# Four transformer blocks on eight cores: residual added by TensorE, masks by VectorE, norm rows handed on by tile

## The chip, the cores and the metric

One Trainium2 chip, all eight NeuronCores, one launch. Each core computes 128 rows of the output. The metric is the device time in microseconds of the slowest core. TensorE is PE here, VectorE is DVE, ScalarE is ACT, GpSimd is POOL, SyncE is SP.

## The reference, cut to what matters

```python
x = x + fp8_product(layernorm(x), ctx)              # "fp8"
x = x + bitlinear_ffn(layernorm(x), w1, w2, w3)     # "ffn0"
x = x + attention(layernorm(x), ctx, mask)          # "attn1": 1 head, additive mask
x = x + moe(layernorm(x), 8 experts, top 2)         # "moe1"
x = x + mla_attention(layernorm(x), ctx, seg)       # "attn2": 16 heads, window mask
x = x + moe(layernorm(x), 32 experts, threshold)    # "moe2"
x = x + token_experts(layernorm(x), 4 experts)      # "moe3"
y = rmsnorm(layernorm(x)) * w_ln1                   # "ln3", then "attn3": 16 heads, causal
h = layernorm(x) + causal_attention(y)
out = x + h + moe(rmsnorm(h) * w_ln2, 8 experts)    # "moe4"
```
Shapes: x is (4, 256, 256), float32. A masked score becomes -1e30 before the softmax.

## The kernel before

A core holds 256 rows of one batch as two tiles of 128 rows (`NT` = 2) by 256 columns, its own rows first, and computes all of them up to `moe3`; the last block is for its own tile alone. Each engine runs a program written out by hand, in order, and engines wait for each other on counting semaphores. Stages follow one another, since each needs the row statistics of the last.

**The seam between two stages.** The stage before leaves its output in one PSUM bank (bank 7, both tiles, in `residual(name, t)`), summed there by TensorE. `add_x` (L1375) adds the residual stream `x` from SBUF in place, one `tensor_tensor` a tile (L1379). `norm_stats` (L1331) takes the statistics of both tiles (L1334, L1337, L1347), GpSimd raises them to -0.5 (L431), and `normed` (L1349) writes `xn`, one instruction a tile (L1365), and counts `xn_ready` up once, behind the last tile. Then three engines go on. TensorE transposes the four 128x128 blocks (L848, `turn_xn`, by column half, then tile) behind `idle_products` (L855): products of zeros, 512 columns wide, into a bank nobody reads; their numbers stand in the table `IDLE`. ACT copies the summed rows back to `x` (L554, `save_x`) and then the second half of the transposes (L548); DVE copies the first half (L1393).

**Opening of the output bank.** In every mixture of experts (`moe_matmuls`, L1024) the bank is cleared by one product of a row of ones with zeros (L1068), after which all down products (L1054) accumulate. `moe1` and `moe2` first run 4 and 6 gate/up chunks (L1040), turn the routing weights (L872) and spread them (L884); `moe3` runs one chunk, spreads, clears, and then runs two more. Attention 2 clears the bank in its sixth turn (L1170), attention 3 before its first output (L1249).

**First attention** (36 to 61 us). TensorE: output of ffn0 (L943), products of attention 2's weights (L970), `kvT` (L978), transposes of `xn`, scores (L988) with the mask as a product (L989), more weight products, transposes of the probabilities (L994), output (L1003), weight products again (L970 x16), key parts (L1010), 6 idle products, transposes of the next `xn`, router (L1020). DVE: adds both tiles (L1547), statistics, `xn`, the row maxima (L1565), eight small weight instructions (L1572 to L1579), three larger ones (to L1584), the window mask of attention 2 (L1586, L1588, twice), four small ones (L1592, L1594), and the addition of both tiles (L1600).

**Attention 2** (107 to 160 us) runs in eight turns of four heads (`QUADS`). A turn on TensorE: each head's scores are three products (L1131) and a fourth, `negid16` by `out01`, that adds -1e30 where the mask leaves out (L1133). DVE: one `tensor_reduce` over 128x1024 for four row maxima (L1793), one `tensor_scalar` that scales and negates them (L1796), the reciprocal of the sums of the turn before (L1801) and the division of its 128x1024 exponentials (L1805); ACT takes the exponentials (L727). Scores of turn i+1 wait for the division of turn i-1. **Attention 3** has four such turns: scores L1215, mask product L1216, maxima L1865 and L1868, division L1875.

Of the kernel before, what the change touches and what calls it, by code (L numbers as in the profile page):

```python
# [53 lines left out]
for m in MOES.values():  # L54
# [28 lines left out]
NORMED = {n: i for i, n in enumerate(n for n in NORM if n != "ln3")}  # L83
TURNED = {n: i for i, n in enumerate(n for n in NORMED if n not in ("fp8", "ffn0"))}
# [8 lines left out]
IDLE = {"context": (6, 8), "ffn0": (6, 18), "turn0": (7, 6), "moe1": (1, 6), "attn2": (3, 16), "moe2": (3, 16), "moe3": (3, 16), "attn3": (3, 22),  # L93
        "moe4": (3, 12)}
# [45 lines left out]
def build(nc, a, out):  # L140
    ctx = ExitStack()
    with ctx:
# [47 lines left out]
        negid16 = sb("negid16", [P, P], BF16)  # L190
# [108 lines left out]
        mxq, nmx, esum, ersum = (sb(n, [P, 2, 4]) for n in ("mxq", "nmx", "esum", "ersum"))  # L299
# [222 lines left out]
        def _(act):  # L522
# [27 lines left out]
            def save_x(name, tiles=NT):  # L550

                act.wait_ge(sem("xn_ready"), NORMED["attn3" if name == "ln3" else name] + 1)
                for t in range(tiles):
                    ins = A.copy(x[:, t, :], residual(name, t))  # L554
                ins.then_inc(sem("x_saved"), 1)
# [164 lines left out]
            for i in range(QUADS + 3):  # L720
                if SHARE_FROM <= i - 2 < QUADS:
                    move_turned2(i - 2)
                if i < QUADS:
                    act.wait_ge(sem("attn_max_ready"), i + 1)
                    for h in range(4):
                        score = head_scores(i, h)
                        ins = A.activation(score, score, ACT.Exp, bias=nmx[:, i % 2, h:h + 1], scale=SCALE2,  # L727
# [62 lines left out]
            def exp3(i):  # L790
                act.wait_ge(sem("attn_max_ready"), QUADS + i + 1)
                for h in range(4):
                    hh = 4 * i + h
                    score = head_scores(i, h)
                    ins = A.activation(score, score, ACT.Exp, bias=nmx[:, i % 2, h:h + 1], scale=SCALE3,
# [24 lines left out]

            move_xnT("moe4", 1)
# [19 lines left out]
        def _(pe):  # L841
            def turn_xn(name, tiles=NT):


                pe.wait_ge(sem("xn_ready"), NORMED[name] + 1)
                for k in range(KD):
                    for t in range(tiles):
                        ins = pe.transpose(ps[:, 6 - k, t * P:(t + 1) * P], xn[:, t, k * P:(k + 1) * P], ident[:, :])  # L848
                    ins.then_inc(sem("xn_turned"), 1)

            def idle_products(name):

                bank, n = IDLE[name]
                for _ in range(n):
                    pe.matmul(ps[:, bank, :], ident16[:, :], zero16[:, :], start=True, stop=True)  # L855

# [123 lines left out]

            turn_xn("attn1")
# [31 lines left out]
            def router(name, w, E_, tiles=NT):  # L1013

                wait_xnT(name)
                if name in SAVED:
                    pe.wait_ge(sem("x_saved"), SAVED[name] + 1)
                for t in range(tiles):
# [5 lines left out]
            def moe_matmuls(name):  # L1024
# [43 lines left out]
                pe.matmul(ps[:, 7, :], ones16[:, :], zero16[0:1, :], start=True, stop=False, skip_group_check=True)  # L1068
# [49 lines left out]
            for i in range(QUADS + 4):  # L1118
                if i < QUADS:
# [6 lines left out]
                    for h in range(4):  # L1126
# [3 lines left out]
                        for j, (q, k) in enumerate(((q_hi, KT_hi), (q_hi, KT_lo), (q_lo, KT_hi))):  # L1130
                            pe.matmul(o, q[:, (2 * g + h // 2) % 4, h % 2, tt * P:(tt + 1) * P], k[:, :],  # L1131
                                      start=(j == 0), stop=False)
                        ins = pe.matmul(o, negid16[:, :], out01[:, tt, :], start=False, stop=True)  # L1133
# [34 lines left out]
                if i == Y_FROM:  # L1168
                    pe.wait_ge(sem("q_fill_read"), len(DVE_FILLS))
                    pe.matmul(ps[:, 7, :], ones16[:, :], zero16[0:1, :], start=True, stop=False, skip_group_check=True)  # L1170
# [38 lines left out]
            def scores3(i):  # L1209
# [3 lines left out]
                for h in range(4):  # L1213
                    o = head_scores(i, h)
                    pe.matmul(o, q3[i % 2][:, h, :], k3[i % 2], start=True, stop=False)  # L1215
                    ins = pe.matmul(o, negid16[:, :], causal01[:, :], start=False, stop=True)  # L1216
# [25 lines left out]
            def outputs3(p):  # L1242
# [3 lines left out]
                if p == 0:  # L1246

                    pe.wait_ge(sem("attn3_k_moved"), QUADS3)
                    pe.matmul(ps[:, 7, 0:D], ones16[:, :], zero16[0:1, 0:D], start=True, stop=False, skip_group_check=True)  # L1249
# [77 lines left out]
        def _(dve):  # L1327
# [3 lines left out]
            def norm_stats(name, src, square=False, tiles=range(NT)):  # L1331
# [8 lines left out]
                if square:  # L1340
                    ch.do(V.tensor_tensor(rtmp[:, some], mv[:, some, 0], mv[:, some, 0], ALU.mult))
                    ch.sync()
                    ch.do(V.tensor_tensor(rtmp[:, some], rtmp[:, some], mv[:, some, 1], ALU.add))
                    ch.sync()
                    V.tensor_scalar(rtmp[:, some], rtmp[:, some], LN_EPS, None, ALU.add).then_inc(sem("var_ready"), 1)
# [3 lines left out]
            def normed(name, one, tiles=range(NT)):  # L1349
                dve.wait_ge(sem("rstd_ready"), NORM[name] + 1)  # L1350
                for t in tiles:
                    last = one(t)
                    if t < tiles.stop - 1:
                        ch.do(last)
# [685 lines left out]
```

## Time and profile before

| | |
|---|---|
| median of 3 runs | 336.0 us (335.37 to 336.85) |
| the profiled execution's own time | 335.87 us |
| its span, first to last instruction, slowest core (core 6) | 334.1 us |
| spans of the eight cores | 329.2 to 334.1 us |
| mean granted TensorE clock of the cores | 0.964 to 0.979 |
| busy on core 6: PE, DVE, ACT, POOL | 85%, 60%, 53%, 44% |

The time is the span of the slowest core and 1.8 us around it. The engines' shares are averages over stages with different limits, and the sections below go by stage.

### The profile page before, as it was taken

The numbers are of one execution on the slowest core, as the hardware profiler recorded it, in microseconds if no ns is written. First come the engines' busy times: TensorE is split into PE (matmuls) and PEld (weight loads), VectorE is DVE, ScalarE is ACT, GpSimd is POOL, SyncE is SP. The second block draws the span as 40 slices with busy tenths as digits, with TensorE's granted clock in tenths as the row PEclk, the third lists the DMA queues.
The fourth block names the chain that finished last, engine by engine and source line by source line (L and its number), as shares of the span: only waits on it lengthen the run. The fifth ranks groups of instructions, "written<-read, shape, count | busy, mean of one in ns | idle before, by whom it ended". The sixth has DMA issues, their size and how long they took to land.

```text
span 334.1 us, 5199 instructions; the slowest of 8 cores (329.2 to 334.1 us)
## 1 busy us (share of the span) xinstructions
PE 285.4 (85%) x1827; PEld 224.2 (67%) x1834; DVE 200.6 (60%) x446; ACT 175.6 (53%) x429; POOL 146.7 (44%) x141
## 2 busy tenths in 40 slices
PE   1196979879987698999887999998888997899996
PEld 0143636769956576766586999985765765478885
DVE  5689647647648757673645865564786875441211
ACT  1586645666214545755594666632643743176651
POOL 2010001688305432604178898841817500069970
PEclk9999976999999879999999999999999996999999
DMA  7999800146940000000126464356065000578400
GB/s 180 241 287 345 300 29 0 49 150 192 200 185 0 0 0 2 2 2 0 50 88 195 143 184 147 115 171 206 2 218 162 0 1 2 162 233 274 180 2 16
DMA packets 13564, 39.36 MB, mean 118 GB/s; under 512 B 2603, under 2 KB 4139, under 8 KB 13323
## 3 DMA queue, kind: packets, MB, share of 16 engines
q1 hardware_dynamic: 13539, 39.04, 38.7%
q8 instruction: 15, 0.25, 0.3%
q14 instruction: 10, 0.08, 0.1%
HBM read 38.90 MB, written 0.13 MB: 117 GB/s over the span
## 4 chain that ended last, share of the span: by engine, by line
PE 61%; DVE 23%; ACT 4%; issue 4%; POOL 4%; DMA 3%; SPq 1%; DVEq 0%
PE ps L1040 13%; PE ps L1054 8%; PE ps L1291 7%; PE ps L1307 4%; PE ps L1131 4%; DMA big<-in_w3T 3%; PE ps L1176 2%; DVE mxq L1793 2%; PE ps L1215 2%; PE ps L1239 2%; POOL rstd L431 2%; PE ps L1165 2%; POOL rounded L437 2%; DVE stats L1334 2%; PE ps L884 2%
## 5 line engine op out<-in xcount | busy, mean ns | idle before, releaser
L437 POOL TENSOR_TENSOR rounded<-raw,rounded 128x512 fp32r<-128x512 f32 (+1 forms) x43 | 50.9, 1185 | 38.1 <-ACT rounded L531 38.1
L1040 PE MATMUL ps<-x_hi,rounded 128*128 128x256 f32 x312 | 51.9, 288 | 1.9 <-POOL rounded L437 1.4
L431 POOL TENSOR_TENSOR rstd<-rtmp,neghalf 128x2 f32<-128x2 f32 (+1 forms) x10 | 7.4, 739 | 98.1 <-DVE rtmp L1347 72.3
L1040 PEld LDWEIGHTS ps<-x_hi,rounded 128*128 128x128 f32 x312 | 42.6, 191 | 3.7 <-issue 1.6
L1054 PE MATMUL ps<-rounded 128*128 128x256 f32 x258 | 38.0, 287 | 3.5 <-DVE rounded L1717 3.5
L1054 PEld LDWEIGHTS ps<-rounded 128*128 128x128 f32 x258 | 33.6, 191 | 5.4 <-issue 2.4
L674 ACT ACTIVATE big<-ps 128x256 f32<-128x256 f32 x43 | 16.6, 387 | 31.9 <-PE ps L1040 31.7
L443 POOL TENSOR_TENSOR rounded<-raw,rounded 128x256 fp32r<-128x256 f32 x43 | 31.8, 738 | 3.1 <-ACT rounded L537 3.1
L1040 PE MATMUL ps<-x_lo,rounded 128*128 128x256 f32 x156 | 31.5, 283 | 0.0
L855 PE MATMUL ps<-zero,ident 128*128 128x512 bf16 x113 | 27.7, 398 | 0.5 <-issue 0.2
L1709 DVE TENSOR_TENSOR ps<-ps,big 128x512 f32<-128x512 f32 (+1 forms) x22 | 15.0, 681 | 20.6 <-PE ps L884 13.2
L531 ACT CAST rounded<-raw 128x512 fp32r<-128x512 f32 (+1 forms) x43 | 25.4, 596 | 0.0
L1040 PEld LDWEIGHTS ps<-x_lo,rounded 128*128 128x128 f32 x156 | 24.3, 191 | 0.1
L513 POOL TENSOR_TENSOR rounded<-big,rounded 128x1024 fp32r<-128x1024 f32 x10 | 23.5, 2374 | 1.4 <-ACT rounded L763 1.4
L1131 PE MATMUL ps<-KT_hi,rounded 128*128 128x256 f32 x64 | 17.9, 341 | 6.5 <-DVE big L1805 4.3
L1927 DVE SCALAR_TENSOR_TENSOR small<-ps,cw,small 128x256 f32<-128x256 f32 x16 | 7.7, 484 | 26.1 <-ACT small L829 26.1
L1717 DVE CAST rounded<-ps 128x512 fp32r<-128x512 f32 (+1 forms) x22 | 14.9, 679 | 13.4 <-PE ps L1054 13.0
L1291 PE MATMUL ps<-rounded,x_hi 128*128 128x512 f32 x64 | 22.2, 431 | 0.0
L727 ACT ACTIVATE ps<-ps,nmx 128x256 f32<-128x256 f32 x32 | 14.3, 446 | 13.8 <-DVE nmx L1796 13.8
L855 PEld LDWEIGHTS ps<-zero,ident 128*128 128x128 bf16 x120 | 11.9, 103 | 14.0 <-issue 2.2
L1131 PEld LDWEIGHTS ps<-KT_hi,rounded 128*128 128x128 f32 x64 | 13.0, 204 | 9.4 <-DVE big L1805 6.6
L537 ACT CAST rounded<-raw 128x256 fp32r<-128x256 f32 x43 | 18.1, 421 | 0.0
(312 smaller groups left out, 629.9 us busy)
## 6 DMA issues: line engine op xcount, KB each, us to landing
raw<-in_moe_w SPq DMA_DIRECT2D x35, 384.0 KB, 3.6
big<-in_moe_w SPq DMA_DIRECT2D x10, 768.0 KB, 8.0
raw<-in_moe_w SPq DMA_DIRECT2D x6, 768.0 KB, 7.0
big<-in_Wo SPq DMA_DIRECT2D x1, 2048.0 KB, 15.3
raw<-in_moe_w SPq DMA_DIRECT2D x8, 256.0 KB, 2.7
big<-in_WuqT SPq DMA_DIRECT2D x1, 768.0 KB, 12.5
big<-in_w1T SPq DMA_DIRECT2D x1, 704.0 KB, 6.9
big<-in_w3T SPq DMA_DIRECT2D x1, 704.0 KB, 10.3
```

The lines of the kernel that those rows point to most:

```text
L437: G.tensor_tensor(gate_lo[n % GATE_SLOTS][:, 0:width], raw[:, n % RAW, 0:width], gate_hi[n % GATE_SLOTS][:, 0:width].bitcast(F32), ALU.sub ...
L443: G.tensor_tensor(down_lo[n % DOWN_SLOTS], raw[:, n % RAW, gate_width(n):chunk_width(n)], down_hi[n % DOWN_SLOTS].bitcast(F32), ALU.subtra ...
L513: G.tensor_tensor(gu4_lo[u % SPLIT4], unit_parts(u)[0], gu4_hi[u % SPLIT4].bitcast(F32), ALU.subtract).then_inc(sem("gu4_split"), 1)
L531: A.copy(gate_hi[n % GATE_SLOTS][:, 0:width], raw[:, n % RAW, 0:width]).then_inc(sem("gate_hi_made"), 1)
L537: A.copy(down_hi[n % DOWN_SLOTS], raw[:, n % RAW, gate_width(n):chunk_width(n)]).then_inc(sem("down_hi_made"), 1)
L674: A.activation(kept_sg[:, c % KEPT, :], ps[:, bank, 0:T], ACT.Silu)
L855: pe.matmul(ps[:, bank, :], ident16[:, :], zero16[:, :], start=True, stop=True)
L1040: ins = pe.matmul(ps[:, c % GU_BANKS, j * T:(j + 1) * T], w[j][:, k, :], v[:, k, :], start=(i == 0), stop=(i == len(passes) - 1))
L1054: ins = pe.matmul(ps[:, 7, t * D:(t + 1) * D], h[i % 2][:, at:at + P], w, start=False, stop=False, skip_group_check=True)
L1131: pe.matmul(o, q[:, (2 * g + h // 2) % 4, h % 2, tt * P:(tt + 1) * P], k[:, :], start=(j == 0), stop=False)
L1291: ins = pe.matmul(ps[:, u % SLOT_BANKS4, :], v[:, k, 0:P], w[u % SPLIT4][:, k, :], start=(i == 0), stop=(i == len(passes) - 1))
L1709: V.tensor_tensor(prod, prod, kept_sg[:, kept, :].rearrange("p c t -> p (c t)"), ALU.mult).then_inc(sem("v_made"), 1)
```

## The change

1. **Residual.** `residual_first` takes the place of the clearing product in `moe1`, `moe2`, `moe3`, attention 2 and attention 3: the clearing product, and then a float32 product of the identity with each tile of the stream. `add_x` and the addition of `xl` ahead of `moe4` are gone. ACT saves `xl` from the bank, and the router of `moe4` waits for that.
2. **Rows handed on by tile.** `xn_ready` counts tiles; `turn_xn` goes by tile, then column half. After ffn0 and after attention 1 each tile is added and its statistics taken before the next tile is waited for. `IDLE` falls from 16 to 11 in three stages, from 22 to 17 in attention 3, from 12 to 9 in `moe4`.
3. **Masks.** The mask products and `negid16` are gone. `out01` and `causal01` hold 0 or -1e30, and `masked` makes, for each head, one `tensor_tensor_reduce`: (score + mask) * -scale back into the bank, with the minimum of the row as the bias of the exponential, whose scale is now -1.
4. **First attention.** Five idle products ahead of its transposes. DVE makes the small weight parts ahead of the row maxima, and the window mask (now six instructions) in `moe1`, behind the routing.
5. The mean square ahead of `moe4` takes two small instructions in place of three.

```diff
+XN_TILES = {n: NT * i for n, i in NORMED.items()}
-IDLE = {"context": (6, 8), "ffn0": (6, 18), "turn0": (7, 6), "moe1": (1, 6), "attn2": (3, 16), "moe2": (3, 16), "moe3": (3, 16), "attn3": (3, 22),
-        "moe4": (3, 12)}
+IDLE = {"context": (6, 8), "ffn0": (6, 18), "turn0": (7, 6), "attn1": (1, 5), "moe1": (1, 6), "attn2": (3, 11), "moe2": (3, 11), "moe3": (3, 11), "attn3": (3, 17),
+        "moe4": (3, 9)}
...
+            act.wait_ge(sem("xn_ready"), XN_ALL["moe4"])
+            A.copy(xl[:, 0, :], ps[:, 7, 0:D]).then_inc(sem("xl_saved"), 1)
...
-                pe.wait_ge(sem("xn_ready"), NORMED[name] + 1)
-                for k in range(KD):
-                    for t in range(tiles):
+                for t in range(tiles):
+                    pe.wait_ge(sem("xn_ready"), XN_TILES[name] + t + 1)
+                    for k in range(KD):
                         ins = pe.transpose(ps[:, 6 - k, t * P:(t + 1) * P], xn[:, t, k * P:(k + 1) * P], ident[:, :])
...
+            def residual_first(stream, tiles):
+                pe.matmul(ps[:, 7, 0:tiles * D], ones16[:, :], zero16[0:1, 0:tiles * D], start=True, stop=False,
+                          skip_group_check=True)
+                for t in range(tiles):
+                    pe.matmul(ps[:, 7, t * D:(t + 1) * D], ident[:, :], stream[:, t, :], start=False, stop=False,
+                              skip_group_check=True)
...
+            idle_products("attn1")
             turn_xn("attn1")
...
-                pe.matmul(ps[:, 7, :], ones16[:, :], zero16[0:1, :], start=True, stop=False, skip_group_check=True)
+                residual_first(x, NT)
...
-                        ins = pe.matmul(o, negid16[:, :], out01[:, tt, :], start=False, stop=True)
...
-                    ins = pe.matmul(o, negid16[:, :], causal01[:, :], start=False, stop=True)
...
-            def add_x(name):
-                wait_saved(name)
-                for t in range(NT):
-                    ch.do(V.tensor_tensor(residual(name, t), residual(name, t), x[:, t, :], ALU.add))
-                ch.sync()
...
+            def masked(i, left_out, scale):
+                for h in range(4):
+                    score = head_scores(i, h)
+                    ins = V.tensor_tensor_reduce(out=score, in0=score, in1=left_out, scale=-scale, scalar=-3.0 * NEG, op0=ALU.add,
+                                                 op1=ALU.min, accum_out=nmx[:, i % 2, h:h + 1])
+                    if h < 3:
+                        ch.do(ins)
+                ch.sync()
+                ins.then_inc(sem("attn_max_ready"), 1)
...
-                    ch.do(V.tensor_reduce(mxq[:, i % 2, :].rearrange("p (a h) -> p a h", a=2),
-                                          ps[:, b:b + 2, :].rearrange("p a (h s) -> p a h s", h=2), AX.X, ALU.max))
-                    ch.sync()
-                    V.tensor_scalar(nmx[:, i % 2, :], mxq[:, i % 2, :], -SCALE2, None, ALU.mult
-                                    ).then_inc(sem("attn_max_ready"), 1)
+                    masked(i, out01[:, i % 2, :], SCALE2)
```

How instructions move, at three places (names left of the arrow are what is written). First DVE, one turn of attention 2, before and in the change:

```order
L1793 TENSOR_REDUCE mxq<-ps 128x4
L1796 TENSOR_SCALAR nmx<-mxq 128x4
L1801 RECIPROCAL ersum<-esum 128x4
L1805 TENSOR_TENSOR big<-ps,ersum 128x1024
L1757 TENSOR_TENSOR big<-ps,qcos 128x512
```
```order
L1739 ISA ps,nmx<-ps,out 128x256
L1739 ISA nmx 128x1
L1739 ISA ps,nmx<-ps,out 128x256
L1739 ISA nmx 128x1
L1739 ISA ps,nmx<-ps,out 128x256
L1739 ISA nmx 128x1
L1739 ISA ps,nmx<-ps,out 128x256
L1739 ISA nmx 128x1
L1804 RECIPROCAL ersum<-esum 128x4
L1808 TENSOR_TENSOR big<-ps,ersum 128x1024
L1765 TENSOR_TENSOR big<-ps,qcos 128x512
```
Two instructions ahead of the reciprocal have become eight: a pass over 128x256 and a read of its accumulator, for each head.

Second TensorE, the opening of the output bank in `moe1`, before and in the change:

```order
L872 MATMUL ps<-ident,cw_parts 128x128 x2
L884 MATMUL ps<-cwT,owner 128x256 x6
L1068 MATMUL ps<-zero,ones 128x512
L1040 MATMUL ps<-x_hi,rounded 128x256 x4
L1040 MATMUL ps<-x_lo,rounded 128x256 x2
```
```order
L884 MATMUL ps<-ident,cw_parts 128x128 x2
L896 MATMUL ps<-cwT,owner 128x256 x6
L863 MATMUL ps<-zero,ones 128x512
L866 MATMUL ps<-x_res,ident 128x256 x2
L1055 MATMUL ps<-x_hi,rounded 128x256 x4
L1055 MATMUL ps<-x_lo,rounded 128x256 x2
```
Two float32 products are new; the same pair stands in `moe2`, `moe3` and attention 2, and one such product in attention 3.

Third DVE in `moe1`, from the end of the routing to the first hidden values, in the change:

```order
L1624 TENSOR_TENSOR cw_parts<-ps,cw_parts 128x2x8
L1723 TENSOR_SCALAR tmp<-kidx,segf 128x256
L1725 SCALAR_TENSOR_TENSOR tmp<-kidx,segl,tmp 128x256
L1727 TENSOR_SCALAR out<-tmp 128x256
L1723 TENSOR_SCALAR tmp<-kidx,segf 128x256
L1725 SCALAR_TENSOR_TENSOR tmp<-kidx,segl,tmp 128x256
L1727 TENSOR_SCALAR out<-tmp 128x256
L1700 TENSOR_TENSOR ps<-ps,big 128x512
```
Before, L1633 was followed at once by L1709 (the L1700 of this row), and the mask stood in the first attention.

## Rows read from the trace of the kernel before

**Rows 1.** The page: shares of the chain that ended last, by engine.
```profile
PE 61%; DVE 23%; ACT 4%; issue 4%; POOL 4%; DMA 3%; SPq 1%; DVEq 0%
```
**Rows 2.** Spans and mean granted clock of two cores.
```profile
core 6: 334.1 us, clock 0.964
core 7: 331.9 us, clock 0.974
```
**Rows 3.** Timeline of core 6, first attention: start, us, engine, line, [idle before <-releaser].
```profile
41.75 0.69 POOL L431 TENSOR_TENSOR rstd<-rtmp,neghalf 128x2 f32<-128x2 f32 x1 [19.38 <-DVE rtmp L1347]
...
43.52 0.66 PE L848 MATMUL ps<-ident,xn 128*128 128x128 f32 x4 [1.67 <-DVE xn L1365]
...
51.93 3.78 PE L1003 MATMUL ps<-ctx_sb,small 128*128 128x256 f32 x8
...
61.15 1.03 PE L1020 MATMUL ps<-router,xnT 128*128 128x8 f32 x8 [0.62 <-ACT xnT L548]
```
**Rows 4.** The same stretch on core 4, whose clock stayed at 1.00 there.
```profile
41.12 0.69 POOL L431 TENSOR_TENSOR rstd<-rtmp,neghalf 128x2 f32<-128x2 f32 x1 [19.90 <-DVE rtmp L1347]
...
48.83 1.99 PE L1003 MATMUL ps<-ctx_sb,small 128*128 128x256 f32 x8 [0.20 <-ACT small L651]
...
52.20 0.89 DVE L1600 SCALAR_TENSOR_TENSOR ps<-ps,rs,x_res 128x256 f32<-128x256 f32 x2
...
53.70 1.47 PE L855 MATMUL ps<-zero,ident 128*128 128x512 bf16 x6
...
56.21 0.66 PE L848 MATMUL ps<-ident,xn 128*128 128x128 f32 x4 [1.05 <-DVE xn L1365]
...
57.72 1.03 PE L1020 MATMUL ps<-router,xnT 128*128 128x8 f32 x8 [0.85 <-DVE xnT L1393]
```
**Rows 5.** Timeline of core 6, seam from moe1 to attention 2.
```profile
91.05 0.77 DVE L1379 TENSOR_TENSOR ps<-ps,x_res 128x256 f32<-128x256 f32 x2 [0.67 <-PE ps L1054]
...
91.85 0.76 DVE L1334 BATCH_NORM_STATS2 stats<-ps 128x6 f32<-128x256 f32 x2
...
94.93 0.65 ACT L554 COPY x_res<-ps 128x256 f32<-128x256 f32 x2 [6.70 <-DVE xn L1365]
94.95 0.66 PE L848 MATMUL ps<-ident,xn 128*128 128x128 f32 x4 [0.47 <-DVE xn L1365]
```
**Rows 6.** Timeline of core 6: opening of moe1's bank, and six float32 products (two records each).
```profile
70.59 0.83 PE L884 MATMUL ps<-cwT,owner 128*128 128x256 bf16 x6 [1.71 <-ACT cwT L565]
71.02 0.70 DVE L1709 TENSOR_TENSOR ps<-ps,big 128x512 f32<-128x512 f32 x1 [6.20 <-PE ps L884]
...
99.46 2.75 PE L1107 MATMUL ps<-qcT,absorbed 96*128 96x256 f32 x12
```
**Rows 7.** Chain of waits of core 6, one turn of attention 2: start, us, what.
```profile
124.69 1.23 DVE mxq L1793
...
125.95 1.19 DVE nmx L1796
...
127.26 1.24 DVE big L1805
...
129.16 0.12 PE ps L1133
```
**Rows 8.** Instructions of tile nmx on core 6: duration ns min/median/max, first and last start.
```profile
L727 ACT ACTIVATION_READ_ACCUMULATOR ps<-ps,nmx x32: 191/203/216, 110.2 to 150.4; 128x1 f32 x32
...
L1796 DVE TENSOR_SCALAR nmx<-mxq x8: 169/360/1208, 109.3 to 148.5; 128x4 f32<-128x4 f32 x8
```
**Rows 9.** Timeline of core 6: GpSimd in attention 2, DVE in attention 3 and ahead of moe4.
```profile
124.61 2.50 POOL L498 TENSOR_TENSOR rounded<-big,rounded 128x512 fp32r<-128x512 f32 x2 [3.86 <-ACT rounded L700]
...
261.63 1.86 DVE L1868 TENSOR_SCALAR nmx<-mxq 128x4 f32<-128x4 f32 x1
...
286.80 0.42 DVE L1906 TENSOR_TENSOR xl<-ps,xl 128x256 f32<-128x256 f32 x1 [3.25 <-PE ps L1261]
...
288.13 0.16 DVE L1343 TENSOR_TENSOR rtmp<-rtmp,mv 128x1 f32<-128x1 f32 x1
```

## What the change will do to the time

> **What bounds the kernel now.** I read the spans of the cores first, then the chain of waits, then the timeline stage by stage, and last single lines. By the chain, TensorE holds 61% and DVE 23% of the span [rows 1]: in the experts TensorE runs without gaps, and at the seams between stages and in the attentions the chain goes through DVE, one instruction behind the other. So an edit counts at a seam by what it takes from DVE, in the experts by what it gives to TensorE, and in the attentions by the loop of both. The spans differ by core [rows 2] with the granted clock, and the time is that of the slowest. The largest single difference is the first attention. From GpSimd's power instruction to the router, core 6 needs 61.15 - 41.75 = 19.4 us [rows 3], core 4 needs 57.72 - 41.12 = 16.6 [rows 4]. The same four output products take 3.78 us on core 6 and 1.99 on core 4, TensorE's 1.2 and 2.4 GHz; before the fall TensorE had been idle for 1.67 us ahead of the transposes (its row L848) [rows 3]. Six of the eight cores lose something there.
>
> **Part by part, for a core at the high clock.**
>
> *First seam.* The statistics of tile 0 no longer stand behind the addition of tile 1: half of the pair that takes 0.76 us [rows 5], **-0.4**. The five new idle products take 5 x 0.21 us (six end within 1.47, with about 0.2 of drain [rows 4]) and lie in the idle 1.67, so they cost nothing; without that idle they would cost 1.1.
>
> *End of the first attention.* On core 4 the output products end at 50.82, but DVE adds only at 52.20 [rows 4], since it is still making masks. Four passes over 128x256 leave (at least 0.385 each by the pair L1379 [rows 5], so 1.5) and the small weight parts go ahead. DVE is then ready at 50.7, adds the second tile at 50.85 and has its statistics at 51.7, 2.2 us before the 53.9 (52.20 + 0.89 + 0.76 and two gaps) of now. The transposes start at 56.21; TensorE's own idle products end at about 55.0, and they become what is late: 1.2 us gained. The copies that follow no longer stand behind DVE's two key products, another 0.2. I take **-1.4** (bounds -0.5 and -2.2).
>
> *Residual on TensorE.* Six float32 products of 256 columns take 2.75 us [rows 6], so 0.46 each. Nine are added: **+4.1**. In moe3 they stand ahead of gate/up chunks that ACT and DVE wait for, in moe1 and moe2 ahead of chunks in a stage where TensorE is the bound, so I hide none. Bounds: 3.0, if a wait of TensorE swallows a third, and 8.5, if all run at the low clock, where a product took 3.78 / 4 = 0.95 [rows 3].
>
> *Additions gone.* Four seams lose 0.77 us and a gap of 0.03 each (row L1379) [rows 5], the seam to moe4 loses 0.42 and one small instruction of 0.16 with its gaps [rows 9]: 3.2 + 0.45 + 0.2, **-3.85**. Nothing hides them: TensorE ends, DVE starts. So the residual as such is about even, 4.1 against 3.85. The shorter `IDLE` entries cost nothing, as 5 x 0.21 is about what the wait loses with the addition and with the hand-over by tile.
>
> *By tile.* TensorE transposes tile 0 while DVE normalises tile 1, which ends the transposes about 0.25 us sooner. But ACT starts its save with the last row and is busy for 0.65 us, as long as the transposes take now, 0.66 [rows 5], and only then copies its half. So ACT is late next, and the five seams gain 0.04 each: **-0.2**.
>
> *Masks in attention 2.* A turn has four mask products fewer, 0.12 each on the chain [rows 7]: -0.48. DVE has four passes with four accumulator reads in place of 1.23 and a small one, about 1.35 in all. The trace shows no such pass. Below, a plain one of this size takes 0.385 [rows 5]; above, ACT's read adds 0.20 [rows 8], so 0.59. I take 0.50 a head, nearer to a pass with a short read, as DVE's small instructions cost little: 2.0 us a turn, +0.65. Six turns have DVE in the loop: 6 x (0.65 - 0.48) = +1.0. The first two turns also lose their mask products ahead of the loop, -0.7; the sixth is TensorE's, -0.5. And a stall goes. L1796 takes 0.17 us at its shortest and 1.21 at its longest [rows 8], and the long one of 125.95 ends at 127.14 where GpSimd's pair of 124.61 ends, 127.11 [rows 7, 9]. It waits for GpSimd. Of the five long ones two stand on the chain, 0.65 and 1.02: -1.7. The new passes read one operand from PSUM, like L1805, whose eight never stretch. Together **-1.9** (from -4.1 at 0.385 to +0.3 at 0.59).
>
> *Masks in attention 3.* Here the same small instruction takes 1.86 [rows 9]. Two turns run ahead of the first division, and TensorE's queue is there as long as DVE's: eight mask products go, -0.9, and 0.4 from the later turns: **-1.3**.
>
> Against the count of passes stands a rule: the Trainium skill (VectorE: DVE Perf Modes, on the TRN2 errata) says that the latency of SBUF operands is paid for each instruction, so that one large tile pays it once and small ones each time; its fit (N + 151) / 0.96 ns gives 0.42 us for 256 elements. With that in place of 0.50 a turn would take 1.7 us, eight turns 2.5 less, and the time would be 326.
>
> **Sum.** -0.4 - 1.4 + 4.1 - 3.85 - 0.2 - 1.9 - 1.3 = **-4.95**. If the idle products hold the clock in the first attention, core 6 gains 19.4 - 16.6 = 2.8 more and comes to 326.4; core 7, which had kept its clock there and lost 1.8 in moe1, comes to 331.9 - 4.95 = 327.0 and is the slowest. The profiled run was 335.87 for a span of 334.1, 1.8 around it: 328.8. The median of the runs, 336.0, is 0.1 above that run, within the scatter. I forecast **328.8 us**.
>
> **Rivals.**
> 1. *The clock falls in the first attention all the same.* For: transposes and two gaps follow the idle products. Against: the seam of [rows 5] has the same pattern behind its idle products and 0.47 us of idle, and stays at 2.4 GHz. Core 6 then keeps its 2.8 and, waiting for TensorE there, does not get the 1.4: 334.1 - 3.55 + 1.8 = 332.4. Chance 0.15.
> 2. *The window masks wait for GpSimd in moe1.* Their passes have their operands in SBUF, and GpSimd is at work there. DVE is idle for 6.20 us [rows 6]; six instructions of 0.4 with a wait of up to 1.02 each take 8.5, so 2.3 more than there is, in front of the first hidden values: 331.1. Against: two long waits in a row need GpSimd without a gap. Chance 0.07. The Trainium skill (SBUF, "Who interferes with whom") has this as an exclusive lock on a port pair that a DVE instruction takes with two SBUF inputs or in a two-port mode; the stretched L1796 agrees with it.
> 3. *The pass with an accumulator is dear, and the kernel slower.* One mechanism: the chain holds eight turns of four passes. The 7.2 us of gain are used up at 0.9 a turn, so at 0.73 us a head. Were the pass to take two cycles an element, 0.385 + 0.27, and its read as long as ACT's, 0.20, a head would take 0.85, 0.35 more than I took: 8 x 4 x 0.35 = 11.2 more, 340. For: nothing in this trace bounds it. Against: every DVE pass of this size here takes one element a cycle. Chance 0.05.
> 4. *Starting earlier is not kept.* If the experts waited for weights and not for TensorE, the seams' gain would end in that wait and the nine products remain: about 335. Against: TensorE's chain through the experts has no DMA in it, of which the whole chain has 3% [rows 1]. Chance 0.05.
>
> **How the numbers follow.** The forecast has 0.68, its own range is 325 to 331: -3.7 to +2.9 for the head's price around it, cut since both ends are unlikely, and +1 to +2 for another core's fall of the clock. With rival 1 the range is 325.0 to 332.5. Half a per cent, 1.7 us, is about what a measurement of this kernel tells from no change. Faster by more (below 334.3): the forecast, rivals 1 and 2, 0.90. Within it: most of rival 4, 0.04. Slower: rival 3 and the rest, 0.06.
>
> **What would show it.** In the new profile: clock 1.00 between the first attention's transposes and its output products on all cores; rows of 0.40 to 0.45 us for the new pass and 0.06 to 0.2 for its read; no small DVE instruction over 0.3 us in attention 2; float32 products of the identity at 0.46; statistics starting 0.03 us after the last down product; the six mask instructions in moe1 done before the first product of weights and hidden values. Wrong would be: a head above 0.73 us, a core still at 1.2 GHz at 50 us, or seams as long as before.

## The result, and the profile after

The changed kernel takes 326.46 us (median of 4 runs, 324.7 to 328.26), beside 335.73 us for the kernel before: ratio 0.970, 95% interval 0.965 to 0.976. The forecast was 328.8 us. The direction and the range held, but the sum behind it did not: a core at the high clock gained 10.9 us, not 4.95, and the slowest core gave some of that back at the low clock. Some executions show a low clock on a whole die and take longer (up to 363 us for the kernel before), and the ratios leave them out. The profiled execution took 328.26 us for a span of 326.4. First the spans of three cores of the changed kernel, and its chain of waits by engine, beside [rows 1, 2].

```profile
core 2: 326.4 us, clock 0.958
...
core 5: 318.0 us, clock 0.995
...
core 7: 325.8 us, clock 0.958
```
```profile
PE 65%; DVE 18%; issue 4%; ACT 4%; POOL 4%; DMA 3%; SPq 1%; DVEq 0%
```

DVE's share of the chain fell from 23% to 18%. The slowest and the fastest core now differ by 8.4 us. Some 7.4 of them are the low clock in five stages; 1.1 is a later start of the first ones. So stages are compared on cores whose clock was the same in them. A stage is the time from one GpSimd power instruction to the next:

| stage, us | before | changed | difference | forecast |
|---|---|---|---|---|
| ffn0 to attn1 | 20.65 | 20.15 | -0.50 | -0.4 |
| attn1 to moe1 | 13.30 | 11.14 | -2.16 | } -1.3 |
| moe1 to attn2 | 35.40 | 35.93 | +0.53 | } for both |
| attn2 to moe2, clock 0.97 in both | 67.99 | 61.95 | -6.04 | -1.8 |
| moe2 to moe3 | 66.29 | 65.81 | -0.48 | +0.1 |
| moe3 to ln3 | 22.46 | 22.41 | -0.05 | +0.1 |
| ln3 to moe4 | 35.67 | 33.44 | -2.23 | -1.5 |

The forecasts are the terms of the prediction, each put in its stage. The rows of the table come from different cores, each at the high clock in its stage (attention 2 apart), and add up to -10.9. At a clock of 1.00 attention 2's stage takes 61.77 to 61.80 in the changed kernel; no core of the kernel before kept the clock there. The two cores compared fell at the same place, 21.5 to 21.8 us into the stage. The power instructions that bound this stage, core 3 of the kernel before and core 2 of the changed one:

```profile
93.95 0.70 POOL L431 TENSOR_TENSOR rstd<-rtmp,neghalf 128x2 f32<-128x2 f32 x1 [4.12 <-DVE rtmp L1347]
...
161.94 0.70 POOL L431 TENSOR_TENSOR rstd<-rtmp,neghalf 128x2 f32<-128x2 f32 x1 [2.54 <-DVE rtmp L1347]
```
```profile
91.48 0.70 POOL L432 TENSOR_TENSOR rstd<-rtmp,neghalf 128x2 f32<-128x2 f32 x1 [3.67 <-DVE rtmp L1359]
...
153.43 0.70 POOL L432 TENSOR_TENSOR rstd<-rtmp,neghalf 128x2 f32<-128x2 f32 x1 [1.74 <-DVE rtmp L1359]
```

**The end of the first attention.** Timeline of core 5 of the changed kernel (start, us, engine, line):

```profile
49.35 1.99 PE L1016 MATMUL ps<-ctx_sb,small 128*128 128x256 f32 x8 [0.19 <-ACT small L652]
50.58 0.49 DVE L1590 SCALAR_TENSOR_TENSOR ps<-ps,rs,x_res 128x256 f32<-128x256 f32 x1 [0.50 <-PE ps L1016]
51.11 0.43 DVE L1347 BATCH_NORM_STATS2 stats<-ps 128x6 f32<-128x256 f32 x1
51.46 0.48 DVE L1590 SCALAR_TENSOR_TENSOR ps<-ps,rs,x_res 128x256 f32<-128x256 f32 x1
...
54.22 1.47 PE L859 MATMUL ps<-zero,ident 128*128 128x512 bf16 x6
...
55.52 0.60 PE L851 MATMUL ps<-ident,xn 128*128 128x128 f32 x4
...
56.74 1.03 PE L1035 MATMUL ps<-router,xnT 128*128 128x8 f32 x8 [0.62 <-ACT xnT L549]
```

DVE is now idle for 0.50 us when the first output comes, and adds it while TensorE works on the second. In [rows 4] it came 1.4 us after both. From the power instruction (41.80) to the router it is 14.94 us, against 16.6. The clock is 1.00 here on all eight cores. TensorE's idle products have become what is late: DVE's rows are ready at 54.67, and the transposes wait until 55.52.

**A turn of attention 2.** The chain of waits of core 5 (start, us, what), to be set beside [rows 7]; below it the accumulator reads of tile `nmx`, beside [rows 8].

```profile
117.52 1.24 DVE big L1808
118.76 0.04 issue
118.80 1.72 PE ps L1146 x12
120.52 0.02 issue
120.54 0.05 DVE ps L1739
120.59 0.30 issue
120.89 0.14 DVE nmx L1739
121.03 0.32 DVE ps L1739
121.36 0.06 DVE nmx L1739
121.41 0.32 DVE ps L1739
```
```profile
L1739 DVE DVE_READ_ACCUMULATOR2_ANT nmx<- x48: 82/142/146, 103.5 to 262.4; 128x1 f32 x48
```

A head costs 0.32 + 0.06 = 0.38 us on the chain, four heads 1.5, where the row maximum and the small instruction had 1.34 at their shortest. The records say 0.43 to 0.47 for a pass and 0.08 to 0.15 for a read, but pass and read overlap. A whole turn takes 4.72 us, from 117.52 to the next division at 122.24. Nothing small is stretched any more.

**The sixth turn, and the opening of moe1's bank.** Timelines of core 5: first attention 2, then moe1.

```profile
128.33 2.50 POOL L499 TENSOR_TENSOR rounded<-big,rounded 128x512 fp32r<-128x512 f32 x2
...
130.83 0.45 PE L1146 MATMUL ps<-KT_hi,rounded 128*128 128x256 f32 x2
```
```profile
61.32 1.35 POOL L438 TENSOR_TENSOR rounded<-raw,rounded 128x512 fp32r<-128x512 f32 x1 [3.29 <-ACT rounded L532]
61.56 1.26 DVE L1723 TENSOR_SCALAR tmp<-kidx,segf 128x256 f32<-128x256 f32 x1
...
63.38 1.46 POOL L438 TENSOR_TENSOR rounded<-raw,rounded 128x512 fp32r<-128x512 f32 x1
63.73 1.26 DVE L1727 TENSOR_SCALAR out<-tmp 128x256 bf16<-128x256 f32 x1
...
66.73 0.70 DVE L1700 TENSOR_TENSOR ps<-ps,big 128x512 f32<-128x512 f32 x1 [1.75 <-PE ps L896]
67.01 0.39 PE L863 MATMUL ps<-zero,ones 1*128 1x512 bf16 x1
67.33 1.13 PE L866 MATMUL ps<-x_res,ident 128*128 128x256 f32 x4
68.11 0.82 PE L1055 MATMUL ps<-x_hi,rounded 128*128 128x256 f32 x4
```

TensorE's scores of the third head start at 130.83, when GpSimd's second subtraction ends (128.33 + 2.50). TensorE has had no gap before them either, with the residual products and the output projections of two turns (L1190) in this turn, so both are late together. The sixth turn takes 6.47 us where it had 5.30. In moe1, two of the six mask instructions run beside GpSimd and take 1.26 us; the first of each kind, begun while GpSimd was idle, took 0.34 and 0.29. They end at 65.0, and DVE still waits 1.75 us for TensorE. The two residual products take 68.11 - 67.33 = 0.78 us, 0.39 each.

### The profile page after: what moved, and what is told of

The parts are those of the page before. It is cut to its first block, busy times and chain, and to the rows that moved or that the text cites. A ratio compares the mean times of both kernels' runs of the same rounds, so it can differ in the third digit from the quotient of the medians.

```text
span 326.4 us, 5180 instructions; the slowest of 8 cores (318.0 to 326.4 us)
## 1 busy us (share of the span) xinstructions
PE 281.0 (86%) x1786; PEld 225.8 (69%) x1786; DVE 197.9 (61%) x510; ACT 175.5 (54%) x430; POOL 147.1 (45%) x141
## 4 chain that ended last, share of the span: by engine, by line
PE 65%; DVE 18%; issue 4%; ACT 4%; POOL 4%; DMA 3%; SPq 1%; DVEq 0%
PE ps L1055 14%; PE ps L1069 8%; PE ps L1304 7%; PE ps L1320 4%; PE ps L1146 4%; DMA big<-in_w3T 3%; PE ps L1229 2%; PE ps L1190 2%; PE ps L866 2%; PE ps L1252 2%; PE ps L1217 2%; DVE ps L1739 2%; PE ps L1164 2%; POOL rstd L432 2%; PE ps L896 2%
## 5 line engine op out<-in xcount | busy, mean ns | idle before, releaser
L1055 PE MATMUL ps<-x_hi,rounded 128*128 128x256 f32 x312 | 55.5, 303 | 1.4 <-POOL rounded L438 0.8
L1055 PEld LDWEIGHTS ps<-x_hi,rounded 128*128 128x128 f32 x312 | 46.2, 204 | 2.6 <-DVE x_hi L1394 0.8
L432 POOL TENSOR_TENSOR rstd<-rtmp,neghalf 128x2 f32<-128x2 f32 (+1 forms) x10 | 7.4, 739 | 89.6 <-DVE rtmp L1359 65.8
L1069 PEld LDWEIGHTS ps<-rounded 128*128 128x128 f32 x258 | 34.3, 195 | 5.2 <-issue 2.7
L675 ACT ACTIVATE big<-ps 128x256 f32<-128x256 f32 x43 | 16.6, 386 | 38.8 <-PE ps L1055 38.8
L1055 PE MATMUL ps<-x_lo,rounded 128*128 128x256 f32 x156 | 33.0, 294 | 0.0
L1700 DVE TENSOR_TENSOR ps<-ps,big 128x512 f32<-128x512 f32 (+1 forms) x22 | 15.0, 681 | 21.3 <-PE ps L896 11.2
L1055 PEld LDWEIGHTS ps<-x_lo,rounded 128*128 128x128 f32 x156 | 25.9, 204 | 0.1
L859 PE MATMUL ps<-zero,ident 128*128 128x512 bf16 x102 | 25.8, 404 | 0.0
L1146 PE MATMUL ps<-KT_hi,rounded 128*128 128x256 f32 x64 | 14.3, 303 | 5.0 <-DVE big L1808 2.7
L859 PEld LDWEIGHTS ps<-zero,ident 128*128 128x128 bf16 x102 | 10.1, 104 | 12.2 <-issue 2.9
L1739 DVE CUSTOM_DVE_ANT_0 ps<-ps,out 128x256 f32<-128x256 f32 x32 | 12.8, 454 | 8.1 <-PE ps L1146 8.0
```

The lines of the kernel that those rows point to most:

```text
L675: A.activation(kept_sg[:, c % KEPT, :], ps[:, bank, 0:T], ACT.Silu)
L1055: ins = pe.matmul(ps[:, c % GU_BANKS, j * T:(j + 1) * T], w[j][:, k, :], v[:, k, :], start=(i == 0), stop=(i == len(passes) - 1))
L1069: ins = pe.matmul(ps[:, 7, t * D:(t + 1) * D], h[i % 2][:, at:at + P], w, start=False, stop=False, skip_group_check=True)
L1146: ins = pe.matmul(o, q[:, (2 * g + h // 2) % 4, h % 2, tt * P:(tt + 1) * P], k[:, :], start=(j == 0), stop=(j == 2))
L1739: ins = V.tensor_tensor_reduce(out=score, in0=score, in1=left_out, scale=-scale, scalar=-3.0 * NEG, op0=ALU.add, op1=ALU.min, accum_out=nm ...
```

## Experiments

Ratios are to the kernel before as it ran beside each group, with the 95% interval: its median was 337.17 us beside runs 1 to 4, 336.68 beside runs 5 to 8 and 335.85 beside runs 9 and 10. Stage lengths come from each run's own trace.

**1. The changed kernel without the five idle products.**

```diff
-"attn1": (1, 5)
+"attn1": (1, 0)
```


> The changed kernel without the five idle products ahead of the first attention's transposes. Stages are measured from one GpSimd power instruction to the next. Theory (the idle products hold the clock): the wait of about 1.7 us ahead of the transposes is empty again, most cores fall to 1.2 GHz between 43 and 52 us, and the stage from attn1 to moe1, 11.14 us on every core of the changed kernel, takes 12.5 to 14 us there; 1 to 2.5 us more in all. Rival (the masks that left the stage shortened TensorE's other waits, and these held the clock): clock stays at 1.00 and the stage at 11.1 to 11.2; time as the changed kernel's.

Measured: 326.79 us, 0.972 (0.965 to 0.978). The clock is 1.00 on all eight cores, the stage 11.14 to 11.15 us. The theory fell: in this kernel the idle products do nothing. Its premise, a wait of 1.7 us, was wrong too. Timeline of core 0 of this run:

```profile
41.96 0.89 PE L851 MATMUL ps<-ident,xn 128*128 128x128 f32 x4 [0.89 <-DVE xn L1373]
```

The wait is 0.89 us, not 1.67: DVE now takes its statistics by tile and hands on the first tile's rows alone.

**2. The kernel before with the idle products alone.**

```diff
+            idle_products("attn1")
             turn_xn("attn1")
```


> The kernel before with only the five idle products ahead of the first attention's transposes added. Theory: the clock stays at 1.00 from attn1 to moe1 on all or nearly all cores, and the stage takes 13.3 us as on the two cores of the kernel before that kept their clock (14.7 to 15.9 on the others); 1 to 2.5 us off the slowest core, ratio 0.993 to 0.997. Rival: the fall comes from the later wait behind the scores while DVE makes masks; then it stays, and the ratio is 1.00.

Measured: 334.99 us, 0.996 (0.992 to 0.999). The stage is 13.30 to 13.31 us on all eight cores, none falls. Core 0:

```profile
43.39 0.66 PE L848 MATMUL ps<-ident,xn 128*128 128x128 f32 x4 [0.49 <-DVE xn L1366]
```

So either cure is enough in the traces kept: with a wait of 1.67 ahead of the transposes six of eight cores fell (four of eight in run 5, at the same wait), with 0.49 (here) or 0.89 (run 1) none. The gain in all was small; in the profiled execution four cores fell later, in moe1, where two did before.

**3. Masks of both attentions by TensorE again.**

```diff
-                    masked(i, out01[:, i % 2, :], SCALE2)
+                    ch.do(V.tensor_reduce(mxq[...], ps[...], AX.X, ALU.max))
+                    V.tensor_scalar(nmx[...], mxq[...], -SCALE2, None, ALU.mult)
```
with `negid16` by `out01` or `causal01` behind each head's scores on TensorE.

> The changed kernel with the masks of attentions 2 and 3 added by TensorE again (four mask products a turn, one row maximum over 128x1024 and one small scaling instruction), all else as changed. Theory (the masks gave some 5 to 6 us in attention 2: four passes at 0.38 a head, and the small instruction no longer waits for GpSimd): the stage from attn2 to moe2 goes from 61.8 to 67 us at the high clock, attn3 to moe4 with ln3 from 33.4 to 35.2, small instructions of 0.9 to 1.2 us are back in attention 2; 6 to 8 us slower in all, 333. Rival (my forecast: masks worth 1.9 and 1.3): attn2 63.7, attn3 34.7, 3.2 us slower, and the rest of the gain is elsewhere.

Measured: 334.04 us, 0.990 (0.984 to 0.995). Attention 2's stage takes 67.17 us at its shortest with a clock of 0.97, against 61.95 in the changed kernel; ln3 to moe4 takes 35.56 against 33.44. The small instruction is back (tile `nmx` of core 0):

```profile
L1745 DVE TENSOR_SCALAR nmx<-mxq x12: 170/172/1862, 104.8 to 270.5; 128x4 f32<-128x4 f32 x12
```

So the masks of the two attentions are worth 5.2 and 2.1 us, not 1.9 and 1.3. This is where most of the gain is.

**4. Residual by DVE again** at four seams; attention 3 keeps its product.

```diff
-                residual_first(x, NT)
+                pe.matmul(ps[:, 7, :], ones16[:, :], zero16[0:1, :], start=True, ...)
...
+            add_x("attn2")
             layernorm("attn2")
```


> The changed kernel with the residual stream of attn2, moe2, moe3 and ln3 added by DVE again (eight float32 products gone, four pairs of additions back, four more idle products at each of these seams); attention 3 keeps its one product. Theory (about even): a seam gets 0.80 longer, a stage's opening 0.78 shorter where TensorE is not waiting for DVE, so moe1 35.9 to 36.0, attn2 61.8, moe2 66.2 (part of the two products was hidden there), moe3 22.4; within 0.5% of the changed kernel, 325 to 328. Rival (the residual on TensorE is what moved attention 2 and the stages): 2 to 4 us slower, 329 or more.

Measured: 325.26 us, 0.967 (0.960 to 0.973), not to be told from the changed kernel. The stages tell more: moe1 36.29 (35.93 with products), attn2 62.57 (61.78), moe2 66.12 (65.81), moe3 22.33 (22.41). Over the four stages the additions cost 1.4 us more than the products. In attention 2 all of the 0.80 counts, as the sixth turn is as long without its two products (6.48) as with them (6.47). What it waits for stands in its timeline, core 0:

```profile
130.99 0.38 PE L1146 MATMUL ps<-KT_hi,rounded 128*128 128x256 f32 x1 [0.20 <-POOL rounded L499]
```

TensorE waits for GpSimd here, so GpSimd's chain hides the products there.

**5. The stretched instruction by itself:** the kernel before, the small instruction with an accumulator output.

```diff
-V.tensor_scalar(nmx[...], mxq[...], -SCALE2, None, ALU.mult
+V.tensor_scalar(nmx[...], mxq[...], -SCALE2, 0.0, ALU.mult, ALU.add, accum_out=spare[:, :]
```


> The kernel before, in which the small instruction that scales the four row maxima (SBUF to SBUF, 128x4) also writes an accumulator to a spare tile: same values, one accumulator read more. Theory (the Trainium skill, SBUF, section on who interferes with whom: the form of tensor_scalar that writes out its accumulator enters no two-port mode and takes no lock on the port pair of GpSimd): the four stretched instances of 0.93 to 1.27 us in attention 2 fall to about 0.17 with 0.06 to 0.14 for the read, the stage from attn2 to moe2 goes from 68.0 to 64.2 to 65 us, attention 3 loses up to 1 us; ratio 0.986 to 0.990. Rival (any small SBUF instruction waits for GpSimd, or the stretch is not on the chain): stage 68.0 to 68.5, ratio 1.00.

Measured: 335.17 us, 0.995 (0.990 to 0.999). Tile `nmx`, core 6:

```profile
L1797 DVE TENSOR_SCALAR_CACHE_REDUCE nmx<-mxq x8: 157/157/157, 105.9 to 142.9; 128x4 f32<-128x4 f32 x8
```

None of the eight is stretched, also where GpSimd is busy beside it. By the Trainium skill (SBUF — State Buffer, "Who interferes with whom") this form enters no two-port mode and takes no shared port; the run agrees, 0.157 us against up to 1.27. The stage falls from 68.0 to between 65.4 and 65.6 on six cores, less than expected: on core 3 of the kernel before the four stretches had 3.9 us together above 0.17 each, but the sixth turn now takes 6.36 for 5.30. Removing the last stretch, 1.03, gains nothing, since the scores then wait for GpSimd's subtractions. ln3 to moe4 falls from 35.67 to 35.10. The total missed the forecast of 0.986 to 0.990. In the profiled execution six of the eight cores fell in moe1 and again in moe2, which hides the gain there; that this explains the other executions is not shown.

**6. Scores handed on by bank:** DVE starts its first two heads while TensorE computes the last two.

```diff
+                        if h % 2:
+                            ins.then_inc(sem("attn_s_ready"), 1)
-                    ins.then_inc(sem("attn_s_ready"), 1)
```


> The changed kernel with TensorE's scores in attentions 2 and 3 handed to DVE by bank (two heads) in place of by turn (four heads). Theory (a turn of attention 2 is now within 0.26 us of TensorE's own work: scores 1.5, query products 0.9, transposes 1.0, outputs 1.1): a turn goes from 4.72 to 4.46 us, not to the 4.0 that DVE's earlier start of 0.7 alone would give; the stage from attn2 to moe2 60.0 to 60.8 in place of 61.8, attn3 to moe4 0.2 to 0.7 shorter than 33.44; ratio to the changed kernel 0.995 to 0.998. Rival (DVE is still the bound of the turn): 0.7 less in each of six turns, stage 57.5 to 58.

Measured: 320.97 us, 0.956 (0.952 to 0.960). The stage takes 59.15 us at a clock of 1.00, ln3 to moe4 32.67. Both are shorter than the theory had them, and the rival's 57.5 is not reached. Timeline of core 3: TensorE's first scores of three turns in a row, and DVE's first pass of one.

```profile
113.76 0.39 PE L1146 MATMUL ps<-KT_hi,rounded 128*128 128x256 f32 x1 [0.99 <-DVE big L1811]
...
118.15 0.39 PE L1146 MATMUL ps<-KT_hi,rounded 128*128 128x256 f32 x1
...
122.54 0.39 PE L1146 MATMUL ps<-KT_hi,rounded 128*128 128x256 f32 x1
```
```profile
114.78 0.43 DVE L1743 CUSTOM_DVE_ANT_0 ps<-ps,out 128x256 f32<-128x256 f32 x1 [0.48 <-PE ps L1146]
```

DVE waits 0.48 us in place of 1.20 for its first pass. Behind the first of these scores TensorE has no idle, and a turn with all its parts takes it 4.39 us, so my bound of 4.46 was near: it holds in the fourth turn (4.40). The third has no output products yet and takes DVE's 3.99. The sixth fell from 6.47 to 5.98. It is TensorE's, which works without a gap up to the third head's scores at 129.67; GpSimd's pair has ended by then (129.46).

**7. Products of zeros in TensorE's longest waits.**

```diff
                     turn_cw(name)
+                    fill_wait(7, 7)
                 for i in range(3):
                     spread_cw(name, i)
```
and likewise in attention 2, moe3 and attention 3.

> The changed kernel with products of zeros in TensorE's longest remaining waits: 7 before the routing weights are spread in moe1 and moe2 (wait of 1.71 us each), 10 in the first and 9 before the third turn of attention 2 (2.34 and 2.15), 12 narrow ones ahead of moe3's first down product (1.66), 3 or 5 narrow ones ahead of the outputs and projections of attention 3. They compute nothing. Theory (each fall to 1.2 GHz follows one of these waits, costs 1.5 to 2.3 us on its core, and a core has between none and five): clock 1.00 on all cores from moe1 to moe4, slowest core 318.5 to 320 us in place of 322.9 to 326.4, spread of the cores under 2 us, time 320 to 322. Rival (the falls come from elsewhere, or the products delay the chain as much): slowest core at 322 to 326, as before.

Measured: 322.93 us, 0.961 (0.957 to 0.965). Two cores of this run:

```profile
core 6: 319.7 us, clock 1.000
core 7: 321.2 us, clock 0.995
```

Time and slowest core are each some 1 us above the theory. Every core stays at 1.00 through moe1, attention 2 and moe3, where the changed kernel lost 1.5 to 1.6 us in moe1 on three cores, up to 2.7 in attention 2 on six and 1.5 in moe3 on five. The spread falls to 2.7 us. In moe2 three cores still fell, at a cost of 0.4 in place of 2.0. In attention 3 the zeros delay the chain: 34.53 for 33.44.

**8. Two parts undone:** transposes only behind both tiles, and the window mask back in the first attention.

```diff
-                for t in range(tiles):
-                    pe.wait_ge(sem("xn_ready"), XN_TILES[name] + t + 1)
+                pe.wait_ge(sem("xn_ready"), XN_TILES[name] + tiles)
```


> The changed kernel with two parts undone that lie in different stages: TensorE transposes only when both tiles are normalised, by column half (as in the kernel before), and the six window mask instructions stand in the first attention again. Theory: by tile was worth 0.04 at a seam, since ACT's save and copy are late next, so the stages from moe1, moe2 and moe3 change by under 0.1 us each (a seam's transposes start later by 0.1 and the copies with them); the masks in the first attention put 2.0 us of DVE work (6 instructions of 0.29 to 0.48) ahead of its reciprocals, of which the addition of the output is late by at most 1.0: stage from attn1 to moe1 11.14 to 12.2, moe1 35.93 or 0.4 less. Rival: by tile worth 0.25 a seam, and the masks hidden behind TensorE in the first attention too, 11.1.

Measured: 331.41 us, 0.986 (0.980 to 0.993), 2 runs. The stage from attn1 to moe1 takes 13.32 us against 11.14. Timeline of core 0:

```profile
50.87 0.29 DVE L1583 TENSOR_SCALAR out<-tmp 128x256 bf16<-128x256 f32 x1
51.20 0.16 DVE L1587 RECIPROCAL rs<-es 128x1 f32<-128x1 f32 x1
...
52.09 0.49 DVE L1596 SCALAR_TENSOR_TENSOR ps<-ps,rs,x_res 128x256 f32<-128x256 f32 x1
...
56.24 0.66 PE L851 MATMUL ps<-ident,xn 128*128 128x128 f32 x4 [1.06 <-DVE xn L1372]
```

The mask ends at 51.16, and the chain goes on from there: with its 2.4 us back on DVE the stage is 2.2 longer, not 1.0. The other part undone may have 0.1 to 0.2 of these 2.2; the run does not separate them. By tile is worth 0.17 us in moe2, 0.11 in moe3, 0.17 in ln3 to moe4, and not 0.04 each. A loss of clock came on top: behind the waits of 1.06 ahead of moe1's transposes and 0.79 ahead of its router all eight cores fell to 1.2 GHz. The length of the wait does not explain it alone: the kernel before has 1.05 and 0.85 there [rows 4], and two of its eight cores fell.

**9. The parts that helped, together:** by bank, zeros in the waits but not in attention 3 (and 7 for 9 ahead of the third turn of attention 2), 2 for 6 idle products ahead of moe1.

```diff
-"moe1": (1, 6)
+"moe1": (1, 2)
```


> The changed kernel with what helped put together: scores handed on by bank (attn2 59.15, attn3 32.67 at the high clock), products of zeros in the waits of moe1, moe2, moe3 and attention 2 (none in attention 3, where they cost 1.1), and 2 in place of 6 idle products ahead of moe1's transposes. Theory (the parts add up: each stage keeps the length it had alone, and moe1 loses the 0.5 to 0.6 by which TensorE's idle products are late there): moe1 35.3 to 35.4, attn2 59.2, moe2 65.8, moe3 22.4, attn3 32.7; slowest core 315 to 317, time 317 to 319, ratio to the kernel before 0.943 to 0.952. Rival (without the later idle products the clock falls in moe1, or the zero products of attention 2, sized for longer waits, delay the scores): moe1 36 to 37 on some cores, or attn2 over 59.8; time 320 or more.

Measured: 317.99 us, 0.946 (0.943 to 0.949). moe1 35.50, attn2 59.15, moe2 65.8 (66.2 where the clock fell), moe3 22.40, ln3 to moe4 32.67. The parts add up. The rival's loss in moe1 came on three of the eight cores, which fell behind the router and took 36.05 to 36.07 there; no core of the changed kernel fell at that place. It cost 0.55 where it came, and the time stayed within the theory.

```profile
core 4: 312.9 us, clock 1.000
core 5: 316.7 us, clock 0.984
```

**10. The same with two query products exchanged.**

```diff
-3: (("own", 7, 7),), 4: (("rope", 3, 7),)}
+3: (("rope", 3, 7),), 4: (("own", 7, 7),)}
```


> The same with the last two query products of attention 2 exchanged: rope part 3 in turn 3 and own part 7 in turn 4, so that GpSimd starts its four additions and subtractions one turn earlier. Theory (the sixth turn, 5.98 us against 4.4 of its neighbours, waits for the last subtraction of GpSimd and not for TensorE): it falls to 5.1 to 5.4 (4.4 and the 0.78 of the residual products), the stage from attn2 to moe2 to 58.3 to 58.7. Rival (it is TensorE's: the residual products and the three turns of output products that stand in it): 5.8 to 6.0, and the turn of the earlier rope part gets longer, stage 59.1 or more.

Measured: 317.08 us, 0.944 (0.941 to 0.947), within the scatter of run 9. The stage is 59.37 for 59.15. GpSimd's last subtraction now ends at 125.6, well ahead of the scores at 127.13, but the sixth turn takes 6.60: with GpSimd out of the way it is TensorE's, with the residual and the output projections of two turns in it (I had expected three). What the fifth turn gained (4.00 for 4.84) the fourth (4.84 for 4.40) and the sixth took back. The rival was right, and more so than it said.

## Why the prediction was right or wrong

- *First seam*, -0.4: measured -0.50. Right. That the five idle products would lie in an idle 1.67 us was wrong: the hand-over by tile had cut that wait to 0.89 (run 1).
- *End of the first attention*, -1.4: 16.6 to 14.94, -1.66. The mechanism held, TensorE's idle products being late next. Run 8 points to the mask passes that left: with the mask back, and the hand-over by tile undone, the stage is as long as before (13.32 for 13.30).
- *Residual on TensorE*, +4.1, and *additions gone*, -3.85: mis-sized. A product took 0.39, not 0.46, and I hid none. In attention 2, where TensorE would have waited for GpSimd without them, both were hidden, and in moe2 part. Eight products against four pairs of additions came out at -1.4 (run 4).
- *By tile*, -0.2: mis-sized. I let ACT's save swallow it; it is 0.11 to 0.17 a seam (run 8).
- *Masks in attention 2*, -1.9: the term that failed, worth 5.2 (run 3). Two steps of it were wrong. "I take 0.50 a head" stood between bounds of 0.385 and 0.59, and the head took 0.38, just below my lower end: I added a read to a pass, and the read starts before the pass has ended. In six turns that is 2.9 us. The estimate of 0.42 by the fit of the Trainium skill (VectorE: DVE Perf Modes, on the TRN2 errata) was nearer than my choice; it is near the record of a pass (0.43 to 0.47), and the 0.38 from one pair's start to the next is below it. And "of the five long ones two stand on the chain": most cores have four of 0.8 to 1.27 us there. Three of them counted, worth 2.5 us when they alone went (run 5), not 1.7. The fourth did not, as I had not seen GpSimd's query chain, which gives 1.1 us back in the sixth turn.
- *Masks in attention 3*, -1.3: measured -2.1 (run 3). I read the 1.86 of the small instruction and gave it no term; it was worth 0.6 (run 5).
- *The clock*: I took core 7 as the slowest and counted one loss of clock on it, 1.8 in moe1; it had others, 0.6 ahead of attention 1 and 1.5 in moe3. That all cores kept the clock in the first attention was right, its cause was not (run 1). The falls after it went on: the slowest core of the profiled run is 8.4 us behind the fastest. So two errors partly cancelled: a core at the high clock gained 6 us more than forecast, and the slowest kept 2.3 of them (328.8 - 326.5). That the time came so near the forecast is luck; the sum for a core at the high clock was wrong by more than half of what was measured.
- *Rivals.* 1 did not happen. Of 2, the stretch happened, but DVE's 6 us of idle held it, with 1.75 left. 3 was excluded by a wide margin, 0.38 against 0.73. 4 did not happen: moe2 and moe3 are no longer than before, and moe1 is longer by 0.53 for the reasons below.

What stays open: moe1's +0.53 is 0.51 from the later router (3.79 us behind the power instruction, for 3.28) and 0.78 of residual, less 0.80 of additions and 0.3 that a wait took up, and 0.36 that nobody ordered: DVE starts one pair of hidden values 0.47 us behind ACT's copy, where the other pairs of the stage need 0.10 (83.40 on core 0, copy done at 82.93), on all eight cores. Run 4 has it too; run 3, whose DVE program is otherwise the same there, does not, and its stage is shorter by that amount. No run told why. Nor was it tried why the clock falls on some cores and not on others at the same wait.

## What to carry to other kernels

Before you cost the replacement of a small instruction, ask how long that instruction really takes: its minimum was 0.17 us and its maximum 1.27 in attention 2, and to be rid of the difference was worth 2.5 us there by itself. Where instructions alternate in a chain, price the distance between their starts, not the sum of their records. And compare stages on cores at the same clock: the total hid a gain of 10.9 us behind a loss of clock, most of which a few products of zeros in TensorE's waits removed.

## What the runs showed of the hardware

- A 128x4 `tensor_scalar` from SBUF to SBUF took 0.17 us alone and up to 1.27 (1.86 in attention 3) beside GpSimd; on core 6 each of the four long ones of attention 2 ended within 0.03 us of GpSimd's pair. The form with an accumulator output took 0.157 each time, with the same GpSimd work beside it. The 128x256 forms took 0.29 and 0.34 alone and 1.26 beside GpSimd.
- A pass over 128x256 with an accumulator and its read start 0.38 us apart from the next pair, with records of 0.43 to 0.47 and 0.08 to 0.15.
- TensorE stayed at 2.4 GHz in the first attention behind waits of 0.49 and 0.89 us ahead of the transposes and fell to 1.2 GHz on six of eight cores behind 1.67 (four of eight in run 5). At the start of moe1, behind waits of 1.05 and 0.8, two of eight cores fell in the kernel before and eight of eight in run 8. Behind unfilled waits of 1.7 to 2.3 us in moe1, attention 2 and moe3, three to six cores of the changed kernel fell; with products of zeros in them, none did.
